# A transformer chain on eight cores: another table of turned choices for the planned order of instructions, with shorter stretches and more kinds of choices

### Which function is being tuned?

```python
# 1: four causal layers, 16 heads of 8, ALiBi slopes, exact-gelu FFN of 512
for i in range(4):
    xn = layer_norm(x, ln1_w[i], ln1_b[i])
    q, k, v = jnp.split(xn @ Wi[i].T + bi[i], 3, axis=-1)
    attn = jax.nn.softmax(einsum('bhqd,bhkd->bhqk', q, k) / math.sqrt(8) + mask, axis=-1)
    x = x + merge(einsum('bhqk,bhkd->bhqd', attn, v)) @ Wo[i].T + bo[i]
    xn = layer_norm(x, ln2_w[i], ln2_b[i])
    x = x + gelu(xn @ ffn1_w[i].T + ffn1_b[i]) @ ffn2_w[i].T + ffn2_b[i]
x = layer_norm(x, final_w, final_b)
# 2: a gated network of ternary weights
h = silu(tlin(x, w1_w, w1_s)) * tlin(x, w2_w, w2_s)
h = gelu(tlin(h, h1_w, h1_s)); h = gelu(tlin(h, h2_w, h2_s)); x = tlin(h, w3_w, w3_s)
# 3: differential attention without a mask
x = concatenate([x1 - lv * x2, x2], axis=-1) @ Wp.T + bp
# 4: 8 experts, each token takes the one with the highest route probability
```

### Which lines change?

The tasks, their costs and their dependencies stay. In the scheduler:

- a stretch is 12.5 us of modelled time and no longer 25, and the table has 55 entries for 28, found anew by a search offline;
- an entry not only seeds the sequence: by its low bits it also sets, for its stretch, the share of choices that are turned over (0.03, 0.06, 0.12 or 0.25 instead of 0.05), how many fills follow each other (RUN, 3, or one more or fewer), how few filled banks count as starved (2, or 3 or 1) and how strongly work of the present mode is kept (KEEP, 2, or one more or fewer); an entry of 0 leaves all at their defaults and turns nothing over;
- a further choice of TensorE can be turned over, that between the first and the second of its tasks that are not fills;
- the stretch moves on with every event of the modelled time, and not only at a choice.

```diff
--- before.py
+++ after.py
@@ -84,8 +84,13 @@
 OWN = HT // 2
 
 
-STRETCH, FLIP = 25.0, 0.05
-TURNS = (13, 1, 58, 0, 21, 21, 23, 10, 51, 38, 2, 0, 17, 40, 0, 5, 34, 41, 1, 42, 11, 0, 8, 62, 35, 34, 2, 19)
+STRETCH = 12.5
+TURNS = (
+    453834, 501439, 733323, 605026, 0, 0, 424109, 0, 0, 0, 544849, 0, 0, 502875, 0, 64596,
+    0, 13871, 901668, 63884, 641676, 195767, 0, 385286, 129365, 0, 0, 347742, 335590, 683408, 91042, 881169,
+    465484, 495837, 952638, 0, 886527, 469901, 0, 208995, 315926, 10115, 0, 925163, 0, 634373, 100439, 545195,
+    40672, 620683, 0, 781470, 875307, 0, 175323,
+)
 
 
 def act_cost(cols):
@@ -270,19 +275,32 @@
 
 
 
+    SHARES, RUNS, STARVED, KEEPS = (0.03, 0.06, 0.12, 0.25), (0, -1, 1, 0), (2, 2, 3, 1), (0, 0, 1, -1)
+
     def __init__(self, turns):
-        self.turns, self.stretch, self.turn, self.value = turns, -1, 0, 0
-
-    def turned_over(self, now):
+        self.turns, self.stretch = turns, -1
+        self.take(0)
+
+    def take(self, turn):
+        self.turn = self.value = turn
+        self.share, self.run, self.starved, self.keep = 0.0, RUN, 2, KEEP
+        if turn:
+            self.share, self.run = self.SHARES[turn % 4], RUN + self.RUNS[turn // 4 % 4]
+            self.starved, self.keep = self.STARVED[turn // 16 % 4], KEEP + self.KEEPS[turn // 64 % 4]
+
+    def pass_to(self, now):
 
         stretch = int(now // STRETCH)
         if stretch != self.stretch:
-            self.stretch, self.turn = stretch, self.turns[stretch] if stretch < len(self.turns) else 0
-            self.value = self.turn
+            self.stretch = stretch
+            self.take(self.turns[stretch] if stretch < len(self.turns) else 0)
+
+    def turned_over(self):
+
         if not self.turn:
             return False
         self.value = (self.value * 1103515245 + 12345) % 2 ** 31
-        return (self.value >> 8) < FLIP * 2 ** 23
+        return (self.value >> 8) < self.share * 2 ** 23
 
 
 class Plan:
@@ -334,7 +352,8 @@
             assert self.events, "no task can start"
             soonest = min(self.events)
             self.events.remove(soonest)
-            now = self.now = max(now, soonest)
+            now = max(now, soonest)
+            self.dice.pass_to(now)
             for e in self.ENGINES:
                 while self.free_at[e] <= now + 1e-9 and self.issue(e, now):
                     pass
@@ -380,7 +399,7 @@
         if not can:
             return False
         others = [t for t in can if t[0] != can[0][0]]
-        if others and self.dice.turned_over(now):
+        if others and self.dice.turned_over():
             can = others + [t for t in can if t[0] == can[0][0]]
         task = can[0]
         d = self.tasks[task]
@@ -403,15 +422,17 @@
     def issue_tensor(self, can, now):
         free = sum(b[0] <= now + 1e-9 for b in self.banks_free)
         pick = self.next_fill(can, free)
-        starved = self.open["score"] + self.open["turned"] < 2
-        if pick and self.dice.turned_over(now):
+        starved = self.open["score"] + self.open["turned"] < self.dice.starved
+        if pick and self.dice.turned_over():
             starved = not starved
-        if not (pick and (starved or 0 < self.fills < RUN)):
+        if not (pick and (starved or 0 < self.fills < self.dice.run)):
             same = {t for t in can if self.tasks[t]["mode"] == self.mode}
-            for task in sorted(can, key=lambda t: (self.tasks[t]["rank"][0] - KEEP * (t in same), self.tasks[t]["rank"][1])):
+            others = [t for t in can if self.tasks[t]["half"] is None and (free or not self.tasks[t]["takes"])]
+            others.sort(key=lambda t: (self.tasks[t]["rank"][0] - self.dice.keep * (t in same), self.tasks[t]["rank"][1]))
+            if len(others) > 1 and others[0][0] != others[1][0] and self.dice.turned_over():
+                others = others[1:]
+            for task in others[:1]:
                 d = self.tasks[task]
-                if d["half"] is not None or d["takes"] and not free:
-                    continue
                 if d["takes"]:
                     self.lodge(task, now)
                 begin = now + (SWITCH if self.mode != d["mode"] else 0.0)
@@ -454,7 +475,7 @@
         if len(may) == 2 and free >= 2 and half(may["score"][0]) != half(may["turned"][0]):
             return [may["score"][0], may["turned"][0]]
         fewest = sorted(may, key=lambda w: self.open[w])
-        if len(may) == 2 and self.dice.turned_over(self.now):
+        if len(may) == 2 and self.dice.turned_over():
             fewest = fewest[::-1]
         for what in fewest:
             if free >= 2 and len(may[what]) > 1 and half(may[what][0]) != half(may[what][1]):
```

### What did one profiled run look like?

How to read it: one execution, slowest core, us unless ns; L and a number is a source line. 1 busy time by engine, 2 the same in 40 slices (tenths; PEclk the granted TensorE clock), 3 DMA queues, 4 the chain that set the end, 5 groups by cost and what they waited for, 6 DMA issues and landing times.

```text
span 770.7 us, 20581 instructions; the slowest of 8 cores (768.2 to 770.8 us)
## 1 busy us (share of the span) xinstructions
PE 730.4 (95%) x8060; PEld 442.8 (57%) x8060; DVE 606.6 (79%) x1509; ACT 564.2 (73%) x1104; POOL 209.7 (27%) x325
## 2 busy tenths in 40 slices
PE   7899999999999999999999999998878998998996
PEld 6555465665545665555565555546746642344996
DVE  4799989988799898899998999944375689992543
ACT  3276988899887979788789988996263485679562
POOL 2313453324312421531512512231112221401000
PEclk9789999999999999999999999999998998999999
DMA  7347223010100210000301110020122120000000
GB/s 173 95 125 191 59 56 84 6 44 3 47 2 19 74 35 16 25 24 9 84 7 43 30 47 1 10 84 7 56 56 61 55 64 2 2 2 2 2 8 7
DMA packets 38557, 33.05 MB, mean 43 GB/s; under 512 B 6976, under 2 KB 33600, under 8 KB 38208
## 3 DMA queue, kind: packets, MB, share of 16 engines
q1 hardware_dynamic: 37600, 30.97, 15.2%
q10 hardware_dynamic: 864, 0.79, 0.4%
HBM read 16.23 MB, written 0.26 MB: 21 GB/s over the span
## 4 chain that ended last, share of the span: by engine, by line
PE 71%; DVE 16%; ACT 6%; issue 5%; DMA 1%; POOL 0%; SPq 0%; POOLq 0%; DVEq 0%; ACTq 0%
PE psum L1436 18%; PE psum L1378 11%; DVE parts L1867 9%; PE psum L1391 9%; ACT probs L1729 5%; PE psum L1407 4%; PE psum L1498 4%; PE psum L1490 4%; PE psum L1560 2%; PE psum L1522 2%; PE psum L1562 2%; PE psum L1461 2%; PE psum L1561 2%; PE psum L1642 2%; PE psum L1549 1%
## 5 line engine op out<-in xcount | busy, mean ns | idle before, releaser
L1729 ACT ACTIVATE probs<-psum 128x512 f32<-128x512 f32 (+1 forms) x736 | 376.0, 597 | 84.8 <-PE psum L1391 47.0
L1867 DVE TENSOR_REDUCE parts<-psum 128x4 f32<-128x512 f32 (+1 forms) x704 | 398.5, 617 | 32.0 <-PE psum L1378 25.2
L1436 PE MATMUL psum<-probs,v_aug 128*18 128x256 f32 (+3 forms) x2816 | 191.8, 386 | 5.6 <-ACT probs L1729 5.2
L1378 PE MATMUL psum<-k_buf,q_buf 64*128 64x512 bf16 (+3 forms) x896 | 189.6, 340 | 3.5 <-DVE parts L1867 1.5
L1391 PE MATMUL psum<-q_buf,k_buf 64*128 64x256 bf16 (+3 forms) x1408 | 186.6, 275 | 2.8 <-DVE parts L1867 1.6
L1407 PE MATMUL psum<-eye,later 64*128 64x128 bf16 (+1 forms) x1280 | 113.1, 208 | 0.0
L1378 PEld LDWEIGHTS psum<-k_buf,q_buf 64*128 64x128 bf16 x896 | 59.6, 94 | 83.3 <-DVE parts L1867 27.1
L1436 PEld LDWEIGHTS psum<-probs,v_aug 128*18 128x18 f32 x2816 | 64.8, 97 | 70.2 <-issue 22.7
L1391 PEld LDWEIGHTS psum<-q_buf,k_buf 64*128 64x128 bf16 x1408 | 72.2, 94 | 53.2 <-DVE parts L1867 14.9
L1407 PEld LDWEIGHTS psum<-eye,later 64*128 64x128 bf16 x1280 | 82.7, 96 | 20.4 <-issue 2.1
L1242 POOL TENSOR_TENSOR o_rec<-o_sum,minus_one 128x16 f32<-128x16 f32 (+1 forms) x15 | 53.7, 3583 | 47.5 <-DVE o_sum L1902 47.4
(11 more groups left out here) (197 smaller groups left out, 959.6 us busy)
## 6 DMA issues: line engine op xcount, KB each, us to landing
q_buf<-q_part SPq DMA_DIRECT2D x60, 64.0 KB, 2.0
k_buf<-k_part SPq DMA_DIRECT2D x30, 128.0 KB, 2.3
q_buf<-q_part SPq DMA_DIRECT2D x24, 128.0 KB, 2.4
k_buf<-k_part SPq DMA_DIRECT2D x48, 64.0 KB, 2.0
f<-in_layer_f SPq DMA_DIRECT2D x8, 256.0 KB, 3.9
th<-in_tern_h SPq DMA_DIRECT2D x2, 1024.0 KB, 8.8
f<-in_moe_w SPq DMA_DIRECT2D x8, 256.0 KB, 4.0
th<-in_moe_w SPq DMA_DIRECT2D x8, 256.0 KB, 3.9
```

Of the source, the lines that this page charges most:

```text
L1378: mm = nc.tensor.matmul(b[:, col:col + m], queries_of(u)[rows, pair, r * P:(r + 1) * P], k_buf[rows, u.layer % 2, pair, kb * HALF:kb * HAL ...
L1436: mm = nc.tensor.matmul(bank(PV_BANK)[32 * h:32 * h + SUMS, c0:u.W], v_augs[u.layer % 2][:, j, u.team // 2 * TEAM + h, (HD + 1) * u.part:( ...
L1729: nc.scalar.activation(probs[:, at % PROBS, 0:u.seen(i)], b, ACT.Exp).then_inc(A["exp_done"], 1)
L1867: taken = nc.vector.tensor_reduce(parts[:, r, h, c:c + m // P], b[:, col:col + m].rearrange("p (c k) -> p c k", k=P), op=ALU.max, axis=AX.X)
```

### How long did it take before?

| | us |
|---|---|
| median of three runs | 785.71 |
| lowest, highest of them | 772.99, 811.23 |
| the profiled execution's own time | 773.04 |
| its span on the slowest core (all cores 768.2 to 770.8) | 770.8 |

### Did it help?

New time over old: 0.9759, so faster.

| | before | changed |
|---|---|---|
| median of four runs, us | 779.81 | 755.14 |
| lowest, highest | 772.99, 811.23 | 754.03, 765.71 |
| profiled execution's own time | 773.04 | 755.07 |
| its span, slowest core | 770.8 | 752.9 |

The change made the kernel faster: the ratio is 0.9759 (95% interval 0.9730 to 0.9787), 18.6 us of 773. The medians contain executions in which one die ran slower; the ratio leaves them out.

A forecast was written before the change was run, and what follows sets the result against it. The prediction took the order's idle time and poor pairing on TensorE, busy nearly all the time, as the bound: 773.0 us less 6 (1 idle and 3 busy in the attention layers, 2 behind) is 767, range 757 to 780.

The forecast's parts named there:

- The attention layers, 4 us forecast: From 20 to 520 us, a better order on TensorE saves 1 us of idle time and 3 us of busy time.
- better pairing of the score matmuls: In the attention layers, more overlapping score matmuls and fewer switches to values shorten TensorE's busy time, by 5 us at most likely.
- Behind them, 2 us forecast: Behind 520 us the chain is dependent; order touches only the waits for g_lo (4.6 us) and mul_lo (4.2), giving 2 us.
- The rival, 790 us by picks that the chip smears: Picks fitted to modelled times act as random; attention-layer waits double from 8.8 to 17.6 us, pairs are lost; chance 0.04.
- The bound against over 2%: Whole kernel: under 757.5 us would take 15.5 of 40.4 idle us or 3% of TensorE's busy time; chance 0.09.

### Why was the prediction right in direction and too small in size?

The main cause: the new table makes a better order in the ternary network, where TensorE had stood idle. That stage fell from 95.7 to 84.0 us, 11.7 of some 20 us that the median core gained: 7.4 us of idle time and 4.2 of busy time. About 3 of these 4.2 us are the granted clock, by an estimate: it stood at 0.5 for 3.4 us of the stage and not for 10.2, and in the changed kernel the cores with 3.4 us at 0.5 took 1.5 us longer for the stage than those with none. With the table cut off ahead of that stage the kernel took 771.3 us, with the table cut off behind it 759.0 us, and the whole table gave 755.1.

- **Direction, and what can't change.** The prediction said that no work changes, only idle time, pairing and order, and that the time falls. The changed kernel has the same 8060 matmuls, and it ended 2.4% faster (ratio 0.9759, interval 0.9730 to 0.9787). The forecast was 6 us and the result 18.6. The time of 755 lies under the range's low end of 757, and the chance given to over 2% was 0.09.
- **The attention layers, 4 us forecast.** The stage up to the last causal exponential got 4.0 us shorter, so the size was right. So was the split into 1 us of idle and 3 us of busy time: in the median of the cores, from 20 us on, idle time went from 8.4 to 7.4 us and busy time from 487.2 to 484.2. The reason given for the busy part, better pairing of the score matmuls, is not shown. Their mean durations stayed at 274 and 385 ns, and their two largest groups were busy for longer, 157.6 us and not 150.0, 143.1 and not 137.0. Part of the 3 us can be the clock, which stood at 0.5 there for 17.1 us and not 20.5 in the median core. No run took one cause of it away.
- **Behind them, 2 us forecast and 16.6 measured: the step that failed.** The prediction took the waits of TensorE for g_lo (4.6 us) and mul_lo (4.2 us), the lower parts of the inputs of two hidden layers, as nearly fixed, as they "stand between whole stages". That was read from names and not from what the engines did ahead of the wait. TensorE issued the third block's projections ahead of the last six matmuls of the gates, so the last product could not start before 574.1 us; VectorE did k, q and v of the third block ahead of the last two products, and took the last at 575.3. The lower parts ended at 577.5 us. In the changed kernel gates and products go first and the projections run in their shadow: the wait for mul_lo is 0.6 us, that for g_lo 2.6, a third one of 2.0 us for a layernorm is gone, and the idle time of TensorE in the stage fell from 12.1 to 4.5 us in one core. That such an order is worth its wait was tested from a kernel whose table ends ahead of the ternary network, where VectorE's order held the products up: preferring the products of the second half by hand brought the time from 771.3 to 767.0 us and the stage from 98.2 to 88.9. What TensorE's order alone is worth was not run.
- **The two later stages** gave another 3.6 and 1.3 us. In the attention of the third block the idle time fell by 1.7 us (9.5 to 7.8), and the clock, at 0.5 for 6.8 us or more in every core before, fell in only two of the eight cores.
- **What a wait costs beyond its length.** The prediction priced idle time at its own length. In the order that the scheduler finds for the ternary network without the table's choices, TensorE waits 5.6 us for mul_lo, and then its granted clock is at 0.5, the lower of its two levels, 1.2 GHz and not 2.4, for 6.8 us in six cores and 3.4 in two, with matmuls of 512 columns 0.43 us apart and not 0.23. The Trainium skill's page "TensorE: Matmul & The Clock Gate" (section "Wait — 56ns, not 53.3ns?") gives 426.7 and 215.7 ns for starts of such matmuls at the two levels; the trace's 0.43 us agrees, and its 0.23 us is a little above. With the wait filled by matmuls of zeros the fall was gone in all eight cores of the profiled execution, and the stage took 94.6 and not 98.2 us. In the timed runs the median core gained 2.3 us (767.5 to 765.2), but the end time, which is the slowest core's, only 1.2, with intervals that overlap. So this part is shown for most cores and not proven in the end time.
- **The rival, 790 us by picks that the chip smears.** It didn't come. The scheduler's modelled end is the time at which its last task ends in its own model. Over six kernels and the one before, with modelled ends from 731.6 to 770.3, the measured time stood 19.7 to 26.3 us above the modelled end; the change took 18.8 us from the modelled end and, by the ratio, 18.6 from the measured time. What the prediction feared is what wrong picks do: with the same settings and another random sequence the kernel took 791.1 us, more than the 786.7 without any table. TensorE's idle time in the causal layers then was 18.4 us, near the 17.6 that the prediction gave this rival. So, as far as one other sequence shows it, the new kinds of choices win nothing by themselves. They, or the shorter stretches, gave the search more to pick from; which of the two did is open, as no search with one of them alone was made.
- **The bound against over 2%.** The prediction held that it would take "15.5 of all 40.4 idle us, or 3% of the busy time". It took some of both: 11.6 us of idle time and 6.3 us of busy time, in the slowest core of each. The bound itself was set too high: 15.5 us is 2.1% of the 730.4 us that TensorE was busy, and 3% only of the attention layers' 491.

### What carries over to other kernels?

Before a wait between two stages is called fixed, read what the releasing engine did while the other waited, and what the waiting engine issued just ahead of it: where either ran work for a later stage, another order may take the wait away. A searched order of a kernel whose order is planned in a model can be trusted on the chip as far as the model has followed it in several kernels, here to within some 7 us over a spread of 39; the same settings with one other sequence of picks lost all of the gain. And count TensorE's idle time in the stages where it isn't full, not its mean: the 95% of before hid a stage at 87%. Every wait taken away there can also take away time at half clock.

### What of the hardware was not expected

Of a kernel in which all eight cores run the same order of instructions, the cores differ by where the granted clock falls. In the changed kernel they span from 747.9 us (mean clock 0.988) to 752.9 us (0.978), and the slowest one is the time. In the ternary network six of its cores had 3.4 us at a clock of 0.5 and took 84.0 to 84.1 us, and the two without it took 82.5. In the attention of the third block six cores without a fall took 93.9 to 94.0 us, one with 6.8 us at 0.5 took 95.8, and one with 10.2 took 97.2; these last two are the slowest cores of the whole kernel. So a change that keeps the clock up in most cores is seen in the median core first (767.5 to 765.2 us with the wait filled by zeros), and in the timed result only as far as the slowest core gains too (1.2 us).
